# Time warping with each row's columns in four segments, in partitions of their own

## The diff under test

Each row's 128 columns are cut into four segments of 32. A segment of the 16 batches has 16 partitions of its own, 64 in all, so that one instruction works on four segments. In one step, segment s works on the row 3s above that of the first segment's; there are 128 + 9 steps. A segment starts its scan from the last column of the segment on its left. That column is moved after each step to the partitions of the segment on its right, by a matmul with a shifted identity into PSUM and a ScalarE operation that writes it (with a bias of 1e30 for the first segment, which has no left one). All rows of distances and costs have buffers of their own, where two chunks of 16 rows took turns before. The loads of distances and the stores of costs go by segment, in pieces of 128 bytes; what is loaded for the path keeps its form.

```diff
--- before.py
+++ after.py
@@ -2395,6 +2395,11 @@
 
 def warped_alignment(m, A):
...
     BIG = 1e30
@@ -2402,6 +2407,10 @@
     CH = T // RB
     G = 4
     W = T + 1
+    SEG, COLS, LAG = 4, T // 4, 3
+    LAST = LAG * (SEG - 1)
+    STEPS = T + LAST
+    PARTS = SEG * NB
     SHUT = 4096.0
     dist_dram = nc.dram_tensor("dist_scratch", (NB, T, T), F32).ap()
     costs_dram = nc.dram_tensor("costs_scratch", (NB, T, T), F32).ap()
@@ -2414,8 +2423,8 @@
         small = sb("small_rows", [T, NB, D])
         yield [(iota[:], A["c_iota"]), (small[:], A["ctx_1024"].rearrange("b s d -> s b d"))]
         C2, sqc, sqx, dist = (sb(n, [128, NB, T]) for n in ("C2", "sqc", "sqx", "dist"))
-        Dm, R = sb("dist_rows", [NB, 2, RB, T]), sb("cost_rows", [NB, 2, RB, W])
-        low = sb("low", [NB, T])
+        Dm, R = sb("dist_rows", [PARTS, STEPS, COLS]), sb("cost_rows", [PARTS, STEPS + 1, COLS + 1])
+        low, wall = sb("low", [PARTS, COLS]), sb("wall", [PARTS, 1])
         above, here = sb("above", [T, NB, W]), sb("here", [T, NB, W])
         lowest, first, nxt, gate = (sb("lowest", [T, NB, T]), sb("first", [T, NB, T]), sb("nxt", [T, NB, W]),
                                     sb("gate", [T, NB, T]))
@@ -2425,39 +2434,57 @@
 
         squared_c, squared_x = m.named("sq_ready", G), m.named("sq_summed", G)
         made, clipped, rooted = m.named("dist_made", G), m.named("dist_clipped", G), m.named("dist_rooted", G)
-        row_done, chosen = m.named("row_done", CH), m.named("chosen", 1)
+        ends = [RB * (c + 1) for c in range(CH)] + [STEPS]
+        row_done, chosen = m.named("row_done", len(ends)), m.named("chosen", 1)
+        padded, stepped = m.named("x_copied", 1), m.named("scores", STEPS)
+        edge_made, edge_moved = m.named("piece_made0", STEPS - LAG), m.named("piece_taken0", STEPS - LAG)
         traced = m.named("turn_added", CH)
         turned, entered_ready = m.named("turned", 1), m.named("turned_moved", 1)
-        under, path_ready, y_ready = m.named("x_copied", G), m.named("ramped", G), m.named("y_ready", G)
+        under, path_ready, y_ready = m.named("o_turned", G), m.named("ramped", G), m.named("y_ready", G)
         first_load = m.n_loads
         opening = Opening(m, ctx, (4, 5, 6, 7))
-        dist_load, gate_load = m.slot_in, m.coef_in
+        dist_load, gate_load = m.slot_in + [m.slot_out[1]], m.coef_in
         cost_store, dist_store = m.slot_out[0], m.dist_out[0]
         gate_store = (m.path_out[0], m.path_out[1], m.dist_out[1])
+
+        def lanes(s):
+            return slice(NB * (SEG - 1 - s), NB * (SEG - s))
+
+        dist_rows = (0, RB, 3 * RB, T)
+        cost_loads, cost_stores = 0, 0
 
         with nc.Block() as block:
             @block.sync
             def _(sp):
+                nonlocal cost_loads, cost_stores
                 opening.sync(sp)
                 for g in range(G):
                     sp.wait_ge(rooted.sem, rooted.at(0, g))
                     sp.dma_start(dist_dram[G * g:G * g + G].rearrange("b i j -> i b j"),
                                  dist[:, G * g:G * g + G, :]).then_inc(dist_store, 16)
                 sp.wait_ge(dist_store, 16 * G)
-                for c in range(2):
-                    sp.dma_start(Dm[:, c], dist_dram[:, c * RB:c * RB + RB, :]).then_inc(dist_load[c], 16)
-                for c in range(CH):
-                    r0 = c * RB
+                sp.wait_ge(padded.sem, padded.at(0))
+                for n, (lo, hi) in enumerate(zip(dist_rows, dist_rows[1:])):
+                    for s in range(SEG):
+                        sp.dma_start(Dm[lanes(s), LAG * s + lo:LAG * s + hi, :],
+                                     dist_dram[:, lo:hi, COLS * s:COLS * s + COLS]).then_inc(dist_load[n], 16)
+                for c, end in enumerate(ends):
+                    begin = ends[c - 1] if c else 0
                     sp.wait_ge(row_done.sem, row_done.at(0, c))
-                    sp.dma_start(costs_dram[:, r0:r0 + RB, :], R[:, c % 2, :, 1:W]).then_inc(cost_store, 16)
-                    if c + 2 < CH:
-                        sp.dma_start(Dm[:, c % 2], dist_dram[:, r0 + 2 * RB:r0 + 3 * RB, :]).then_inc(dist_load[c % 2], 16)
-                    sp.wait_ge(cost_store, 16 * (c + 1))
-                    rows = min(RB, T - 1 - r0)
-                    sp.dma_start(above[r0 + 1:r0 + 1 + rows, :, 1:W],
-                                 costs_dram[:, r0:r0 + rows, :].rearrange("b i w -> i b w")).then_inc(m.loaded, 16)
-                    sp.dma_start(here[r0:r0 + RB, :, 1:W],
-                                 costs_dram[:, r0:r0 + RB, :].rearrange("b i w -> i b w")).then_inc(m.loaded, 16)
+                    for s in range(SEG):
+                        lo, hi = max(begin - LAG * s, 0), min(end - LAG * s, T)
+                        if hi > lo:
+                            sp.dma_start(costs_dram[:, lo:hi, COLS * s:COLS * s + COLS],
+                                         R[lanes(s), LAG * s + lo + 1:LAG * s + hi + 1, 1:COLS + 1]).then_inc(cost_store, 16)
+                            cost_stores += 1
+                    sp.wait_ge(cost_store, 16 * cost_stores)
+                    lo, hi = max(begin - LAST, 0), end - LAST
+                    below = min(hi, T - 1)
+                    sp.dma_start(above[lo + 1:below + 1, :, 1:W],
+                                 costs_dram[:, lo:below, :].rearrange("b i w -> i b w")).then_inc(m.loaded, 16)
+                    sp.dma_start(here[lo:hi, :, 1:W],
+                                 costs_dram[:, lo:hi, :].rearrange("b i w -> i b w")).then_inc(m.loaded, 16)
+                    cost_loads += 2
 
                 sp.wait_ge(chosen.sem, chosen.at(0))
                 pieces = ((96, 128), (64, 96), (0, 64))
@@ -2471,11 +2498,13 @@
                     if n >= 2:
                         sp.wait_ge(traced.sem, traced.at(0, n - 2))
                     sp.dma_start(gates[:, n % 2], gate_dram[:, r0:r0 + RB, :]).then_inc(gate_load[n % 2], 16)
-                sp.wait_ge(m.loaded, 16 * (first_load + 2 * CH))
-            m.n_loads += 2 * CH
+                sp.wait_ge(m.loaded, 16 * (first_load + cost_loads))
+            m.n_loads += cost_loads
 
             @block.gpsimd
             def _(pool):
+                pool.memset(Dm[:, 0:LAST, :], 0.0)
+                pool.memset(Dm[:, T:STEPS, :], 0.0).then_inc(padded.sem, 1)
                 opening.gpsimd(pool)
                 for g in range(G):
                     x4 = m.XT[:, G * g:G * g + G, :]
@@ -2503,6 +2532,13 @@
                     mm(m.PS[:, g, :], m.ones[:], sqx[:, G * g:G * g + G, :].rearrange("p a c -> p (a c)"),
                        start=False, stop=True).then_inc(made.sem, 1)
 
+                for t in range(STEPS - LAG):
+                    pe.wait_ge(stepped.sem, stepped.at(0, t))
+                    if t >= 4:
+                        pe.wait_ge(edge_moved.sem, edge_moved.at(0, t - 4))
+                    mm(m.PS[0:PARTS, 4 + t % 4, 0:1], m.ident[0:PARTS, NB:NB + PARTS], R[:, t + 1, COLS:COLS + 1],
+                       start=True, stop=True).then_inc(edge_made.sem, 1)
+
                 pe.wait_ge(traced.sem, traced.at(0, CH - 1))
                 nc.tensor.transpose(m.PS[:, 4, 0:NB], count[:], m.ident[0:NB, 0:NB]).then_inc(turned.sem, 1)
                 for g in range(G):
@@ -2520,6 +2556,10 @@
                     d4 = dist[:, G * g:G * g + G, :]
                     act.wait_ge(clipped.sem, clipped.at(0, g))
                     act.activation(d4, d4, ACT.Sqrt).then_inc(rooted.sem, 1)
+                for t in range(STEPS - LAG):
+                    act.wait_ge(edge_made.sem, edge_made.at(0, t))
+                    act.activation(R[:, t + LAG + 1, 0:1], m.PS[0:PARTS, 4 + t % 4, 0:1], ACT.Identity,
+                                   bias=wall[:, 0:1]).then_inc(edge_moved.sem, 1)
 
             @block.vector
             def _(dve):
@@ -2528,38 +2568,42 @@
                     c4 = m.CT[:, G * g:G * g + G, :]
                     dve.tensor_scalar(C2[:, G * g:G * g + G, :], c4, -2.0, None, ALU.mult)
                     dve.tensor_tensor(sqc[:, G * g:G * g + G, :], c4, c4, ALU.mult).then_inc(squared_c.sem, 1)
-                dve.memset(R[:], BIG)
+                dve.memset(R[:, 0, :], BIG)
+                dve.memset(R[:, 1:LAG + 1, 0:1], BIG)
+                dve.memset(wall[:], 0.0)
                 dve.memset(above[0:1, :, 1:W], BIG)
                 dve.memset(above[:, :, 0:1], BIG)
                 dve.memset(here[:, :, 0:1], BIG)
                 dve.memset(nxt[:, :, T:W], SHUT)
                 dve.memset(count[:], float(T - 1))
                 dve.drain()
-                dve.memset(R[:, 1, RB - 1, 0:1], 0.0)
+                dve.memset(R[PARTS // 2:PARTS, 0, 0:1], 0.0)
+                dve.memset(wall[PARTS // 2:PARTS], BIG)
+                dve.drain()
+                dve.memset(R[PARTS // 2:PARTS - NB, 0, 0:1], BIG)
+                dve.memset(wall[PARTS // 2:PARTS - NB], 0.0)
```

(30 more changed lines are left out.)

## What the kernel has to compute

```python
def _dtw_cost(D):                        # D: 128 x 128 distances of one batch
    row0 = jnp.cumsum(D[0])
    def row_step(prev_row, d_row):
        first = d_row[0] + prev_row[0]
        def col_step(left, inp):
            d_ij, up, diag = inp
            r = d_ij + jnp.minimum(jnp.minimum(up, left), diag)
            return (r, r)
        _, rest = lax.scan(col_step, first, (d_row[1:], prev_row[1:], prev_row[:-1]))
        row = jnp.concatenate([first[None], rest])
        return (row, row)
    _, rows = lax.scan(row_step, row0, D[1:])
    return jnp.concatenate([row0[None], rows], axis=0)

R = _dtw_cost(D)
i_idx, j_idx, valid = _backtrack(R, T_small, T_large)   # the cheapest path, from the last corner
expanded = jnp.zeros((T_large, d)).at[j_idx].add(small[i_idx] * valid[:, None])
...
x = _layernorm(x + _L3_xattn_ref(ctx_1024, x), axis=-1)
```

## Baseline

| | before |
|---|---|
| time, median of 3 runs | 1918.72 us (1918.61 to 1920.85) |
| the profiled execution's own time | 1916.62 us |
| its span | 1914.8 us |
| busy share of the span, PE / PEld / DVE / ACT / POOL | 77% / 56% / 62% / 42% / 22% |

### Profiler output for the unedited kernel

How to read it: one execution, slowest core, us unless ns; L and a number is a source line. 1 busy time by engine, 2 the same in 40 slices (tenths; PEclk the granted TensorE clock), 3 DMA queues, 4 the chain that set the end, 5 groups by cost and what they waited for, 6 DMA issues and landing times. The chain is left out here.

```text
span 1914.8 us, 34381 instructions
## 1 busy us (share of the span) xinstructions
PE 1483.5 (77%) x13139; PEld 1073.7 (56%) x13139; DVE 1187.4 (62%) x2843; ACT 809.9 (42%) x1905; POOL 428.6 (22%) x498
## 2 busy tenths in 40 slices
PE   6997387799897999995999979999999798200016
PEld 3676354466556777774888855666666476100014
DVE  4887746587584555554666647544333598787663
ACT  2885234499324555552555535422222486000003
POOL 3432234432001244443222210000000343000022
PEclk9998589899897999997999989999999899655558
DMA  3000000000101000003000000000000000121100
GB/s 80 2 3 10 23 1 31 4 3 2 66 1 44 2 2 1 2 2 133 2 2 2 1 20 1 1 1 1 1 0 1 24 3 14 39 44 27 36 8 23
DMA packets 31220, 31.72 MB, mean 17 GB/s; under 512 B 5632, under 2 KB 26961, under 8 KB 30417
## 3 DMA queue, kind: packets, MB, share of 16 engines
q1 hardware_dynamic: 30193, 29.13, 5.5%
q10 hardware_dynamic: 864, 0.39, 0.1%
HBM read 25.32 MB, written 4.19 MB: 15 GB/s over the span
## 5 line engine op out<-in xcount | busy, mean ns | idle before, releaser
L1913 ACT ACTIVATE sub_act_g<-psum 128x512 f32<-128x512 f32 x160 | 95.0, 597 | 294.6 <-PE psum L1873 294.5
L1938 DVE TENSOR_TENSOR sub_hid<-sub_act_g,psum 128x512 f32<-128x512 f32 x160 | 109.6, 686 | 172.9 <-ACT sub_act_g L1913 171.9
L1883 PEld LDWEIGHTS psum<-sub_experts_d,sub_hid 128*128 128x128 f32 x1280 | 165.5, 191 | 77.0 <-issue 61.7
L1883 PE MATMUL psum<-sub_experts_d,sub_hid 128*128 128x128 f32 x1280 | 170.6, 277 | 6.9 <-DVE sub_hid L1938 6.7
L1872 PE MATMUL psum<-all_XT,sub_experts_g 128*128 128x512 f32 x320 | 168.3, 608 | 1.9 <-DVE sub_hid L1938 1.9
L185 POOL TENSOR_SCALAR all_X<-all_X,sub_norm_st 128x128 f32<-128x128 f32 x44 | 37.1, 853 | 591.5 <-DVE sub_norm_st L169 580.8
L1873 PE MATMUL psum<-all_XT,sub_experts_u 128*128 128x512 f32 x320 | 166.0, 600 | 0.0
L2507 PE MATMUL psum<-all_ident,sub_count 16*128 16x16 f32 x1 | 0.3, 282 | 210.7 <-DVEq L2588 210.7
L213 ACT ACTIVATE sub_norm_st<-sub_norm_st,all_eps 128x16 f32<-128x16 f32 x11 | 3.4, 308 | 294.6 <-DVE sub_norm_st L167 294.6
L2507 PEld LDWEIGHTS psum<-all_ident,sub_count 16*128 16x128 f32 x1 | 0.2, 176 | 211.5 <-DVEq L2588 211.5
L492 PE MATMUL psum<-all_ident,sub_P 128*128 128x128 f32 x768 | 107.1, 284 | 7.2 <-ACT sub_PT L608 3.6
(11 more groups left out here) (481 smaller groups left out, 3573.2 us busy)
## 6 DMA issues: line engine op xcount, KB each, us to landing
sub_experts_g<-in_f_g SPq DMA_DIRECT2D x1, 2048.0 KB
sub_experts_u<-in_f_u SPq DMA_DIRECT2D x1, 2048.0 KB
sub_experts_d<-in_f_d SPq DMA_DIRECT2D x1, 2048.0 KB
all_X<-in_x SPq DMA_DIRECT2D x4, 256.0 KB, 4.3
dist_scratch<-sub_dist SPq DMA_DIRECT2D x4, 256.0 KB, 2.9
sub_dist_rows<-dist_scratch SPq DMA_DIRECT2D x8, 128.0 KB, 3.5
costs_scratch<-sub_cost_rows SPq DMA_DIRECT2D x8, 128.0 KB, 3.0
sub_here<-costs_scratch SPq DMA_DIRECT2D x8, 128.0 KB, 3.9
```

The costliest lines, as they stand in the source:

```text
L1883: last = mm(m.PS[:, 4 + e % 2, j * 128:(j + 1) * 128], hid[:, e % 2, c, j * 128:(j + 1) * 128], wd[:, chunks * e + c, :], start=(c == 0), ...
L1913: act.activation(act_g[:, n % 2, :], m.PS[:, 2 * (n % 2), :], ACT.Silu).then_inc(silued.sem, 1)
L1938: dve.tensor_tensor(hid[:, e % 2, u % chunks, :], act_g[:, n % 2, :], m.PS[:, 2 * (n % 2) + 1, :], ALU.mult).then_inc(freed.sem, 1)
```

## A guess before measuring

VectorE's serial row loop was taken as the bound: 109.5 us becomes 137 steps of 0.62 us, 85 us, a gain of 24.5 us; the ends lose 2.5 us. 1918.7 - 24.5 + 2.5 = 1896.7; predicted 1896 us, range 1884 to 1908.

## Timing with the edit

Run time went down by 1.2%.

| | before | after |
|---|---|---|
| median | 1918.66 us | 1896.34 us |
| lowest and highest run | 1916.1, 1920.85 us | 1892.58, 1898.83 us |
| the profiled execution's own time | 1916.62 us | 1898.34 us |

The ratio is 0.988, with a 95% interval of 0.9861 to 0.99: the kernel became 22.3 us, or 1.2%, faster. The prediction was 1896 us.

What follows compares the result with a forecast made beforehand.

Steps and rivals of the forecast that it cites:

- VectorE's serial row loop sets the time there: Cost-table row recurrence: VectorE works alone, 0.855 us a row, 109.5 us in all, every microsecond on the path to the end.
- the border is not waited for: Row loop: trip VectorE, TensorE, ScalarE, VectorE of about 1.2 us fits in three steps less a scan, 1.6 us.
- the strongest way to a slower kernel: Row loop: border chain of 2.4 us instead of 1.2 makes steps 0.88 us, time about 1932 us; chance of slower 0.05.
- the size of the scan: Row loop: a VectorE scan falls from 0.413 us at 128 columns to a taken 0.24 us at 32.
- The sum: Whole kernel: 1918.7 us, less 24.5 won in the rows, plus 2.5 lost at the ends, gives 1896.7 us.
- the two values weighed for the scan: 32-column scan: about 0.32 us at the minimum's slope, or 0.22 us if its whole excess over the minimum is per column.
- the ends of the loop: Before the first row and behind the last: memset, first distance load, last store and load together lose 2.5 us.
- the memset that went: Ahead of the row loop: a 3.5 us memset goes, of which 2 us is counted as won.
- four loads in 128-byte pieces: Ahead of the first row: the first distance load becomes four transfers of 128-byte pieces, 3 us more.
- 1.5 us lost behind the last row: After the row loop: the last store and load, 7.0 us before, cost 1.5 us more behind the previous chunk's.

## Afterwards

### Why the prediction was right, and where two of its terms were not

**Main cause.** The kernel became 22.3 us faster (1918.66 to 1896.34 us) because the two VectorE operations of each row of the cost table, which nothing overlaps, became shorter: the minimum fell from 280 to 183 ns and the scan from 413 to 276 ns when 128 columns became 32. With the idle time between them a row went from 0.855 us to 0.639 us; 128 rows of 109.5 us became 137 steps of 87.6 us, 21.9 us less. With two segments of 64 columns, nothing else of the change undone, the operations took 213 and 339 ns, the rows 95.8 us, and the kernel 1908.06 us. So it is the length of the operations that earns, not the new buffers, loads or stores, which that run kept in form. It is the columns that count, not the partitions: a scan of 128 partitions by 128 columns took 400 ns in the kernel before, against 413 ns for 16 by 128.

**Right: VectorE's serial row loop sets the time there.** Each row waited for the one before and no other engine ran, so the gain in the loop should arrive at the end whole. It did, as near as these times tell: 21.9 us in the loop of the two traces, 22.3 us between the medians.

**Right: the border is not waited for.** The border is a segment's last column, which TensorE and ScalarE carry to the segment on its right. Its trip was taken as 1.2 us, against some 1.6 us that the three rows between neighbouring segments (the lag) leave. The trip takes 0.72 us in the trace, with 0.88 us to spare, and the scans waited for ScalarE 0.4 us in all. With the border not moved, and the scan still reading its start value from SBUF, a step took the same 0.639 us. With a lag of one row the trip shows: a step grew to 1.024 us and the kernel took 1945.89 us. A border that is waited for had been named as the strongest way to a slower kernel; at a lag of three, by these numbers, the wait begins with a trip over about 1.6 us, more than twice the true one.

**Off: the size of the scan.** The sum took 0.24 us for a scan of 32 columns, 0.20 us for the minimum and 0.62 us for a step; they were 0.276, 0.183 and 0.639 us, and the gain in the rows was 21.9 us, not 24.5. Over 137 steps the scan cost 4.9 us more than taken and the minimum 2.3 us less, so a part of the error in the scan was hidden by luck. One of the two values weighed for the scan, 0.22 us, came from the guess that its excess over the minimum goes by the column; for a scan with a constant start this was right (217 ns). The other, 0.32 us at the slope of the minimum, should by its own two rows (280 and 188 ns for 128 and 16 columns) have been 0.33 us. What the sum left out is that the scan no longer starts from a constant but from a column in SBUF. That alone costs 59 ns a scan, 137 times, 8 us: with a constant start and no border the kernel took 1887.55 us, and with a start from SBUF and still no border 1896.83 us. So more than a quarter of what shorter operations could give (109.5 - 79.6 = 29.9 us with a constant start) is paid back for that operand. The Trainium skill's page "DVE: opcode table, instruction layouts, handler registers and perf-mode slots" says under "Datapath and trigger behaviour" that the scan runs at half throughput. The runs agree: a scan costs (413 - 217) / 96 = 2.04 ns for each column more, the minimum (280 - 183) / 96 = 1.01 ns.

**Off: the ends of the loop.** A loss of 2.5 us was counted: 2 us won by the memset that went, 3 us lost by four loads in 128-byte pieces, 1.5 us lost behind the last row. From the first operation on the context to the first row it took 22.7 us instead of 23.5 us, and behind the last row 6.8 instead of 7.0 us: about 1 us won, and nothing lost behind the last row. The four loads in small pieces cost less than the 3 us counted. From the issue of the first of them to the first row it took 4.1 us, where the load of 128 KB needed 3.2 us: 0.9 us lost (3.4 us in each of the four kernels of the experiments, so 0.2 us there). VectorE's whole wait ahead of the first row still stayed at 7.1 us, because the distances came out later and further apart: their stores no longer ran one behind the other, and the loads were issued 3.0 us after VectorE's last operation on the distances, not 4.1 us. The loads for later rows, 8.7 us to land at the longest, came while VectorE worked.

Of the memset's 3.5 us only 0.7 us arrived: VectorE ended its last operation on the distances 15.6 us after the first one on the context, where it had been 16.3 us. With the memset gone, VectorE stood 3.1 us before TensorE's sums of the distances. TensorE was late by its clock. The windows are 5 us each in the two traces, from where each reaches this sublayer; the columns are the window, its length, the busy time (and instructions) of each engine, PEclk (the granted clock as a share of 2.4 GHz), the DMA engines' busy share and GB/s. Before:

```profile
core 0: us, PE busy (x) PEld busy (x) DVE busy (x) ACT busy (x) POOL busy (x), PEclk, DMA share, GB/s
1620.30:1625.30 5.00, 3.56 (x16) 2.95 (x16) 4.70 (x14) 1.84 (x4) 4.53 (x6) 0.50 0.39 105
1625.30:1630.30 5.00, 3.43 (x25) 2.80 (x25) 5.00 (x6) 0.59 (x1) 3.63 (x3) 0.92 0.00 0
```

After:

```profile
1625.00:1630.00 5.00, 3.55 (x16) 2.96 (x16) 4.69 (x14) 1.85 (x4) 4.52 (x6) 0.50 0.41 112
1630.00:1635.00 5.00, 3.43 (x18) 3.34 (x18) 5.00 (x6) 0.59 (x1) 3.63 (x3) 0.55 0.00 0
```

Both stand at 1.2 GHz (0.50) in the first window, after TensorE had little to do around the layer norm (busy 1.25 us of the 5 us before). In the second the kernel before is granted 0.92, the one after only 0.55, and it makes 18 matmuls instead of 25. What the memset is worth at the earlier rise is seen in the two kernels in which the border was not moved: they too leave the memset out, but their second window has 25 matmuls at 0.92, as before the change. There VectorE waited 1.6 us for the sums, and ended its last operation on the distances after 14.3 us, 2.0 us earlier than before the change: the 2 us that were counted. So this term was right in itself, and the later rise took about 1.3 us of it. The later rise is in all three traced kernels that move the border and in none of the three that do not, with one traced execution each; no run shows why.

**The sum.** 24.5 us won and 2.5 us lost gave 22 us; 21.9 us won in the rows and about 1 us at the ends were measured in the trace, and 22.3 us between the medians. That the total was hit to within 1 us is luck: the gain in the rows was taken 2.6 us too high and the ends 3.5 us too low, and the two errors nearly cancelled. The two profiled executions differ by 18.3 us only: the one after reached the sublayer 4.7 us later (1628.99 against 1624.29 us), through sublayers that the change does not touch. With that taken out the traces differ by 23.0 us, and 21.9 + 1.0 us of it are the two parts above. The medians are what counts; runs of one kernel spread by 5 to 6 us.

### What to carry to other kernels

A serial loop of short operations has a fixed price and a price per column: take both from two lengths of the same operation with the same kinds of operands, then ask what a shorter one leaves. Here a quarter of the columns made the two operations together only 1.5 times shorter: by the slopes above, some 0.15 us of the minimum's 0.183 us and some 0.21 us of the scan's 0.276 us do not go by the column, and 0.18 us of idle time a step does not shrink. A chain through other engines costs the loop nothing when a lag is longer than the chain, as here (0.72 us of about 1.6 us): compare its length with the lag's steps, and look at what reading its result costs the operation that uses it, which no wait will show.

### What the runs showed that was not expected

- A scan of 64 x 32 whose start value is read from SBUF took 276 ns, whether or not other engines were moving that column; with a constant it took 217 ns.
- A border of 64 values went from VectorE through TensorE and ScalarE back to SBUF in 0.72 us at a granted clock of 1.2 GHz: 0.05 us to TensorE's start, 0.37 us for two passes of the matmul with their weight loads, 0.04 us to ScalarE, 0.26 us for its write.
- The step's idle time rose from 0.163 to 0.180 us and stayed there without the wait for the border. The signal that each scan gives was kept in every run, so whether it is the cause was not tried.
- In the row loop the DMA engines moved 18,674 packets in 36.7% of 16 x 87.7 us, 28 ns each at 0.2 KB, against 5,904 packets in 18.3% of 16 x 109.6 us before, 54 ns each at 0.6 KB. Packets a third as long on average took about half as long each. The share stayed far from full, and in the loop no operation of VectorE waited for a load after the first.
